# Where the feed-forward's layer norm keeps its two intermediate results on VectorE

**Trace summary.** One profiled execution on the slowest core, in us unless ns is written; L12 is line 12 of the kernel. 1 busy time (PEld: TensorE's weight loads), 2 busy tenths in 40 slices (PEclk: granted clock), 3 DMA queues, 4 the chain that ended last, 5 costly groups with the idle time before them and its releaser, 6 DMA issues.

```text
span 1776.2 us, 73872 instructions
## 1 busy us (share of the span) xinstructions
PE 1688.0 (95%) x30944; PEld 981.9 (55%) x30944; DVE 1556.0 (88%) x2724; ACT 1253.0 (71%) x2325; POOL 1426.1 (80%) x1264
## 2 busy tenths in 40 slices
PE   3789999999999999999999999999999999999986
PEld 1355555555555555555555555555555555555552
DVE  5768999889989899889998899988998989988976
ACT  3566686767876777767778668677687677776764
POOL 1667888987889887988879888898788888788872
PEclk9899999999999999999999999999999999999998
DMA  3013233141312422133321313314131242212340
GB/s 113 22 40 71 51 84 81 40 95 41 82 40 53 106 66 55 30 71 80 82 65 34 79 43 86 84 37 93 42 84 38 53 107 65 55 31 57 75 94 24
DMA packets 94054, 113.13 MB, mean 64 GB/s; under 512 B 42318, under 2 KB 59484, under 8 KB 93724
## 3 DMA queue, kind: packets, MB, share of 16 engines
q1 hardware_dynamic: 93724, 108.41, 25.9%
HBM read 19.22 MB, written 1.05 MB: 11 GB/s over the span
## 4 chain that ended last, share of the span: by engine, by line
PE 61%; DVE 15%; POOL 10%; issue 8%; ACT 3%; SPq 1%; DMA 1%; POOLq 0%; DVEq 0%; ACTq 0%
PE bank L630 12%; PE bank L714 8%; PE bank L655 8%; PE bank L646 6%; PE bank L731 6%; PE bank L675 5%; PE bank L692 4%; DVE qn L1321 3%; PE bank L759 3%; DVE qc L1321 3%; POOL AB L1609 2%; POOL AB L1598 2%; POOL hb L1643 2%; DVE ssq L1328 2%; PE bank L774 2%
## 5 line engine op out<-in xcount | busy, mean ns | idle before, releaser
L1598 POOL TENSOR_TENSOR AB<-qc,qn 128x512 f32<-128x512 f32 x384 | 486.9, 1273 | 105.4 <-DVE qn L1321 103.3
L1609 POOL TENSOR_TENSOR AB<-AB,rinv 128x512 f32<-128x512 f32 x384 | 411.5, 1095 | 34.7 <-DVE rinv L1344 34.7
L630 PE MATMUL bank<-wqkv,XT 128*128 128x512 f32 x768 | 382.2, 600 | 4.6 <-DVE qn L1321 4.5
L1616 POOL TENSOR_TENSOR Pb<-Pb,p_rden 128x512 f32<-128x512 f32 x192 | 200.4, 1044 | 134.4 <-DVE p_rden L1365 132.1
L1004 ACT ACTIVATE qkT<-bank 128x512 f32<-128x512 f32 x384 | 228.9, 596 | 109.3 <-PE bank L655 107.6
L995 ACT ACTIVATE sq<-bank 128x512 f32<-128x512 f32 x384 | 228.4, 595 | 96.1 <-PE bank L630 96.0
L1328 DVE TENSOR_REDUCE ssq<-sq 128x8 f32<-128x512 f32 x384 | 258.4, 673 | 10.2 <-ACT sq L995 9.5
L1321 DVE TENSOR_TENSOR qc<-bank,rt 128x512 f32<-128x512 f32 x384 | 258.6, 673 | 8.8 <-ACT sq L995 5.9
L1321 DVE TENSOR_TENSOR qn<-bank,rt 128x512 f32<-128x512 f32 x384 | 261.5, 681 | 0.0
L714 PEld LDWEIGHTS bank<-PT,V 64*64 64x64 f32 x12288 | 197.0, 134 | 95.3 <-issue 89.2
L655 PE MATMUL bank<-ident,AB 128*128 128x128 f32 x1536 | 243.1, 281 | 4.5 <-ACT qkT L1004 3.3
(11 more groups left out here) (145 smaller groups left out, 2523.0 us busy)
## 6 DMA issues: line engine op xcount, KB each, us to landing
V<-V SPq DMA_DIRECT2D x672, 64.0 KB
rep<-du SPq DMA_DIRECT2D x64, 512.0 KB, 4.7
wqkv<-in_Wqkv SPq DMA_DIRECT2D x36, 256.0 KB, 3.4
XV<-XT SPq DMA_DIRECT2D x96, 64.0 KB, 2.2
wo<-in_Wo SPq DMA_DIRECT2D x6, 512.0 KB, 5.4
BC<-BC SPq DMA_DIRECT2D x8, 256.0 KB
w<-in_W SPq DMA_DIRECT2D x6, 341.0 KB, 4.5
BC<-BC SPq DMA_DIRECT2D x8, 128.0 KB
```

The costliest lines, as they stand in the source:

```text
L630: pe.matmul(R[u % 2][:], XT[:, s % NB, (u % 2) * P:(u % 2 + 1) * P], wqkv[:, (u // 2) * 512:(u // 2 + 1) * 512], start=True, stop=True).th ...
L1598: pool.tensor_tensor(AB[:, n % NAB, :], qc[:, u % 2, :], qn[:, u % 2, :], ALU.add).then_inc(rs_done, 1)
L1609: pool.tensor_tensor(o, o, r, ALU.mult).then_inc(nm_done, 1)
```

**Old kernel.**

- time, median of 3 runs: 1778.52 us (1778.05 to 1781.15)
- span of the profiled execution: 1776.2 us
- PE busy: 1688.0 us (95%)
- DVE busy: 1556.0 us (88%)
- POOL busy: 1426.1 us (80%)
- ACT busy: 1253.0 us (71%)

**Task.**

```python
def ffn_layer(x, g, bln, W1, b1, W2, b2):
    mu = x.mean(-1, keepdims=True)
    var = ((x - mu) ** 2).mean(-1, keepdims=True)
    xn = (x - mu) / jnp.sqrt(var + 1e-05) * g + bln
    hg = xn @ W1 + b1
    a, gate = jnp.split(hg, 2, -1)
    return a * jax.nn.gelu(gate, approximate=False) @ W2 + b2
...
for i in range(DEPTH):
    x = attn_layer(shift_tokens(x), Wqkv[i], q_scale[i], k_scale[i], Wo[i]) + x
    x = ffn_layer(shift_tokens(x), ln_g[i], ln_b[i], W1[i], b1[i], W2[i], b2[i]) + x
```

**Change tried.** The first two of the three operations write their results over the variance in its PSUM bank. Before, the first wrote to `yv2` (which is the SBUF tile `sqx`) and the second to `yv`. The third reads its first operand from that bank. The number of operations and their sizes are the same.

```diff
                 dve.wait_ge(yv_done, s // 2 + 1)
-                link(dve.scalar_tensor_tensor(yv2[:], c_pair("var", s), 1e-5, yv2[:], ALU.add, ALU.mult))
-                link(dve.scalar_tensor_tensor(yv[:], yv2[:], 3.0, yv[:], ALU.subtract, ALU.mult))
-                dve.scalar_tensor_tensor(centered(s), yv[:], -0.5, centered(s), ALU.mult, ALU.mult).then_inc(xn_done, 1)
+                v = c_pair("var", s)
+                link(dve.scalar_tensor_tensor(v, v, 1e-5, yv2[:], ALU.add, ALU.mult))
+                link(dve.scalar_tensor_tensor(v, v, 3.0, yv[:], ALU.subtract, ALU.mult))
+                dve.scalar_tensor_tensor(centered(s), v, -0.5, centered(s), ALU.mult, ALU.mult).then_inc(xn_done, 1)
```

**After the run.** Change in run time: -0.26%.

| | before | changed |
|---|---|---|
| median of 13 runs | 1779.06 us (1776.08 to 1781.71) | 1774.85 us (1771.16 to 1777.13) |
| ratio of the times | 1 | 0.9974 (95%: 0.9966 to 0.9982) |
| profiled execution, span | 1776.2 us | 1773.9 us |
| VectorE busy | 1556.0 us | 1530.2 us |
| GpSimd busy | 1426.1 us | 1405.5 us |

By the ratio the kernel became 0.26% faster, about 4.6 us (the two medians lie 4.2 us apart). VectorE lost 25.8 us of busy time and GpSimd, of which no instruction was touched, lost 20.6 us. Ten times as much work time went as time was gained.

What follows compares the result with a forecast made beforehand. TensorE was taken as the bound: about 6 us of softmax-multiply waits, 2 us of rotation waits and 1 to 2 us of smaller ones, about 9.5 us off 1778.5, gave 1769 us, 1759 to 1778 in 8 of 10 cases.

Steps and rivals of the forecast that it cites:

- What bounds the kernel: Whole kernel: TensorE, busy 1688 of 1776 us, sets the time; VectorE gives back only idle time it or GpSimd causes.
- The price of the operations: Norm's second and third operations on VectorE: about 0.69 us each, about 1.15 us less per pair, 28 us in all.
- The share of GpSimd: GpSimd's six multiplies beside the norm, 6.94 us before: the change should give back about 0.7 us per pair.
- The conversion into time: TensorE's waits: about 6 us from the softmax multiply, 2 us from the rotation, 1 to 2 us from smaller ones.
- The rival: Norm's first two operations, writing the bank they read, take some 1.3 us each: about 1783 us; chance of slower 0.06.
- Its other rival: TensorE meets another wait a microsecond later, the likeliest way to no change; chance of within 0.2% 0.21.

Runs made afterwards that it cites:

- the run with both additions at the norm: Changed kernel plus two GpSimd multiplies beside the norm and two VectorE operations in each norm: median 1777.45 us, ratio 0.999 to the kernel before.

**Why the prediction was right and where it was wrong.**

The main cause: the kernel is faster by 0.26% (ratio 0.9974, 0.9966 to 0.9982) because GpSimd is no longer held up beside the norm. Its six multiplies there take 6.05 us instead of 6.94, and in four of the 23 stretches between norms TensorE no longer waits for a GpSimd multiply that comes behind them; these four are 3.25 us shorter. With two added multiplies that make GpSimd's run there as long as before, and VectorE left short, the ratio was 1.0004 (0.9992 to 1.0016). With VectorE made as long as before, and GpSimd left short, it was 0.998 (0.9968 to 0.9991), and the four stretches kept their shorter lengths.

**What bounds the kernel: right.** The prediction said that TensorE sets the time, busy for 1688 of 1776 us, and that VectorE can only give back what TensorE idles. With the norm's first two operations left out, VectorE had another 37 us less to do and the ratio was 0.9975 (0.9963 to 0.9987). VectorE's wait for the scores grew from 72.6 us to 98.0 us with the change and to 131.5 us without those two operations.

**The price of the operations: right.** It put the second and third operations at 0.69 us each instead of 1105 and 1426 ns; they took 700 and 692 ns. It put 28 us of busy time on VectorE, and 25.8 us went.

**The share of GpSimd: right, a little low.** It expected 0.7 us per pair of sequences, because six multiplies beside the norm took 6.94 us, where six alone would take 6.2. They took 6.05 us after the change, 0.89 us less, and 20.6 us in all. The Trainium skill, SBUF — State Buffer, section Who interferes with whom, says that a VectorE instruction with two SBUF inputs contends with a GpSimd instruction that reads SBUF, and that one with at most one SBUF input, outside the modes that use both of VectorE's ports, does not. The traces agree: the multiplies went from 1095 to 1043 ns with the second SBUF operand gone, and stayed at 1045 ns when VectorE was filled up to its old length with operations that read one operand from PSUM and one from SBUF.

**The conversion into time: this step failed.** The prediction took the idle time of TensorE before the softmax's transposes, 8.9 us for waits on GpSimd's multiply, and said: "I take about 6 us of the first", 2 us of the 6.1 us that TensorE waited for VectorE's rotation, and 1 to 2 us of smaller ones, 9.5 us in all. Measured were 2.4 us of the first (8.9 to 6.5 us), none of the second (6.1 to 6.4 us), and about 4.6 us of the whole time. Totals over the span were turned into time as if most of the waits stood behind a norm and would go with the delay there. The waits of the kernel before, up to the start of the first norm at 159 us, show what should have been taken off first:

```profile
PE bank L646 <- DVE qn L1321: 4.1, 2, 3.4
PE bank L692 <- POOL Pb L1616: 3.8, 4, 1.7
```

3.8 of the 8.9 us and 4.1 of the 6.1 us lie in the start of the pipeline, where no norm has run. Behind only four of the 24 norms did the change remove a wait of TensorE for that multiply and shorten the stretch with it. The waits were 0.9, 0.9, 0.9 and 0.4 us, and the four stretches lost 3.25 us. A fifth, of 0.3 us between the 22nd and the 23rd norm, went without gain (69.30 and 69.40 us), and new ones came elsewhere, such as 0.6 us behind the first norm, which is why the sum fell by only 2.4 us. Behind the other norms most of GpSimd's saving turned into waiting for VectorE's softmax denominators (132.1 us before, 147.6 us after), which in turn wait for TensorE. The prediction had looked at one norm, the 11th, which is one of the four.

The remaining 1.4 us of the 4.65 us between the 2nd and the last norm of the two traces isn't tied to the change. 1.2 us of it lies in two stretches in which TensorE had stops of 1.37 and 1.43 us before, for which the profile names no cause, and of 0.86 and 0 us after. Single stretches differ by up to 1 us from one execution to the next, as 10 to 11 does (70.30 us before, 71.35 us with VectorE lengthened).

**The rival: it did not come.** The fear was that an operation that reads and writes one PSUM bank takes some 1.3 us. The first takes 693 ns and the second 700 ns. The time that the prediction gave for that case, 1783 us, doesn't follow from its own delay either: 0.3 us for each of 24 pairs is 7.2 us, which makes 1785.7. Its other rival, that TensorE meets another wait a microsecond later, is not what took the rest: behind most norms TensorE had no wait for GpSimd's softmax multiply that could go.

**What to carry to other kernels.**

When two engines disturb each other at SBUF, look for an operand that could as well lie in PSUM, and look at both engines' rows: here one change shortened two queues by 25.8 and 20.6 us. But before a shorter queue is turned into time, lay the bounding engine's waits out by stretch and count those that stand behind the changed work; a total over the span (here 8.9 us, of which 3.1 us in four waits turned into time) holds the start of the pipeline and places that the change doesn't reach. A delay that is put in to test a theory has to be checked in the trace for its place: a GpSimd delay of 0.9 us one step too early gave a ratio of 1.0009, the expected loss, by another wait.

**What the runs showed of the hardware.**

Reading and writing the same PSUM bank in one VectorE operation cost 8 ns more than writing to SBUF (medians of the norm's first operation, changed and before: 700 and 692 ns, 128x512 in 4-byte floats).

In two executions a short stop of TensorE was followed by half its clock for about three microseconds. With VectorE lengthened, TensorE stood idle for 1.69 us near 1005 us. The windows there (us, busy time and count of TensorE, of its weight loads, VectorE, ScalarE, GpSimd, granted clock, DMA share, GB/s):

```profile
1004.00:1005.00 1.00, 0.00 (x0) 0.00 (x0) 0.00 (x0) 0.13 (x1) 1.00 (x2) 1.00 0.13 25
1005.00:1006.00 1.00, 0.39 (x35) 0.38 (x34) 0.00 (x0) 0.00 (x0) 0.71 (x1) 1.00 0.05 12
1006.00:1007.00 1.00, 1.00 (x18) 0.92 (x6) 0.75 (x2) 0.00 (x0) 0.00 (x0) 0.57 0.04 8
1007.00:1008.00 1.00, 1.00 (x3) 0.48 (x3) 0.63 (x1) 0.79 (x2) 0.00 (x0) 0.50 0.14 29
1008.00:1009.00 1.00, 1.00 (x3) 0.48 (x2) 0.64 (x1) 0.41 (x2) 0.00 (x0) 0.50 0.11 21
1009.00:1010.00 1.00, 1.00 (x3) 0.20 (x3) 0.70 (x3) 0.52 (x1) 0.63 (x1) 0.72 0.77 176
1010.00:1011.00 1.00, 1.00 (x8) 0.95 (x7) 1.00 (x3) 0.38 (x1) 1.00 (x2) 1.00 0.99 197
```

The granted clock goes from 2.4 to 1.2 GHz (0.50) and back; a group of four matmuls in it took 3.17 us, which took 1.88 us in the kernel before. At the same place the kernel before stood idle for 1.43 us and kept its clock at 1.00 over the 15 us around it. The stretch from the 13th to the 14th norm took 71.92 us there and 73.85 us here, and 73.87 us in the run with both additions at the norm, where TensorE also stood idle for 1.69 us and the clock also fell. Of the difference of 1.9 us, 0.26 us is the longer stop. What lengthened the stop isn't shown by these traces, nor that the stop alone brought the clock down.

Executions of one kernel spread by 6 to 11 us here, more than the change's 4.6 us, and the spread goes with the clock. Of 32 executions of the kernel before, the ten with a mean granted clock of 0.994 or more have a median of 1775.7 us, the ten with 0.991 or less one of 1779.8 us.
